# Second-layer window attention by two quarters in two row groups, and both layers interleaved by steps of two units in one order by tile shape

**Profiler page.** One profiled execution on the slowest core, in us unless ns is written; L12 is line 12 of the kernel. 1 busy time (PEld: TensorE's weight loads), 2 busy tenths in 40 slices (PEclk: granted clock), 3 DMA queues, 4 the chain that ended last, 5 costly groups with the idle time before them and its releaser, 6 DMA issues. The chain is left out here.

```text
span 4615.8 us, 94522 instructions
## 1 busy us (share of the span) xinstructions
PE 4000.8 (87%) x36073; PEld 2636.8 (57%) x36073; DVE 2704.9 (59%) x6367; ACT 2324.1 (50%) x5518; POOL 1272.6 (28%) x1743
## 2 busy tenths in 40 slices
PE   4889899888988989899888998989899888998976
PEld 2556565565655556565565665556565565665654
DVE  4556575565756656566565756656566565756543
ACT  2546455454555646455464555646455464554621
POOL 2232322223222232322323232232322323223110
PEclk9999999999999999999999999999999999999975
DMA  2000000000000000000000000000000000000000
GB/s 61 1 6 2 8 2 1 9 2 8 2 3 7 1 9 2 8 2 1 9 2 8 2 3 7 1 9 2 9 2 1 9 2 8 2 1 6 1 3 3
DMA packets 32382, 25.72 MB, mean 6 GB/s; under 512 B 4368, under 2 KB 30544, under 8 KB 31856
## 3 DMA queue, kind: packets, MB, share of 16 engines
q1 hardware_dynamic: 31856, 18.72, 1.4%
HBM read 14.52 MB, written 4.19 MB: 4 GB/s over the span
## 5 line engine op out<-in xcount | busy, mean ns | idle before, releaser
L555 ACT ACTIVATE ATT<-PS,NMX 128x512 f32<-128x512 f32 x1024 | 703.5, 687 | 1152.6 <-DVE NMX L753 1150.3
L753 DVE TENSOR_REDUCE NMX<-PS 128x1 f32<-128x512 f32 x1024 | 689.6, 684 | 745.5 <-PE PS L996 736.1
L996 PE MATMUL PS<-QKT 64*128 64x512 f32 x2048 | 612.9, 679 | 207.2 <-ACT ATT L555 116.2
L1004 PE MATMUL PS<-ID,ATT 128*128 128x128 f32 x4096 | 674.2, 289 | 104.8 <-ACT ATT L555 64.3
L1004 PEld LDWEIGHTS PS<-ID,ATT 128*128 128x128 f32 x4096 | 453.0, 144 | 423.7 <-issue 271.1
L1027 PE MATMUL PS<-ATT,VE 128*64 128x128 f32 x8192 | 579.5, 285 | 7.4 <-ACT ATT L562 5.8
L1027 PEld LDWEIGHTS PS<-ATT,VE 128*64 128x64 f32 x8192 | 453.9, 140 | 97.3 <-issue 84.1
L562 ACT ACTIVATE ATT<-PS 128x512 f32<-128x512 f32 x800 | 471.3, 591 | 56.7 <-PE PS L1004 52.4
L1138 PEld LDWEIGHTS PS<-KP,QP 32*64 32x64 f32 x8192 | 292.1, 138 | 317.9 <-ACT WATT L630 210.1
L485 POOL COPY RECB<-REC 128x512 f32<-128x512 f32 x128 | 78.4, 612 | 1243.0 <-DVE REC L758 1243.0
L1138 PE MATMUL PS<-KP,QP 32*64 32x64 f32 x8192 | 364.0, 230 | 60.0 <-ACT WATT L630 24.0
(11 more groups left out here) (196 smaller groups left out, 6404.4 us busy)
## 6 DMA issues: line engine op xcount, KB each, us to landing
X<-in_x SPq DMA_DIRECT2D x32, 256.0 KB, 2.9
out<-X1B SPq DMA_DIRECT2D x16, 256.0 KB, 2.2
WQKV<-in_wqkv SPq DMA_DIRECT2D x1, 768.0 KB, 4.7
WG<-in_wg_t SPq DMA_DIRECT2D x1, 576.0 KB, 6.0
WU<-in_wu_t SPq DMA_DIRECT2D x1, 576.0 KB, 7.1
WD<-in_wd_t SPq DMA_DIRECT2D x1, 576.0 KB, 7.1
WO<-in_wo_t SPq DMA_DIRECT2D x1, 512.0 KB, 5.3
W<-in_w SPq DMA_DIRECT2D x2, 256.0 KB, 3.7
```

Of the source, the lines that this page charges most:

```text
L555: act.activation(PR[:, u % NP, :], PS[:, plan.bank("scores", u), :], ACT.Exp, bias=NMX[:, u:u + 1], accum_out=SUM[:, u:u + 1]).then_inc(s. ...
L753: dv.tensor_reduce(NMX[:, u:u + 1], PS[:, plan.bank("scores", u), :], AX.X, ALU.max, negate=True).then_inc(s.neg_max, 1)
L996: pe.matmul(PS[:, banks[half], :], QKT[rows, g % 2, j % 2, t * P:(t + 1) * P], QKT[rows, g % 2, 2, :], start=True, stop=True).then_inc(s.s ...
L1004: last = pe.transpose(PS[:, bank, k * P:(k + 1) * P], PR[:, v % NP, k * P:(k + 1) * P], ID[:, :])
```

**Old kernel.**

- median of 3 runs: 4609.9 us (4609.53 to 4616.12)
- profiled execution: its own time, span: 4617.72 us, 4615.8 us
- PE busy, weight loads: 4000.8 us (87%), 2636.8 us (57%)
- DVE, ACT, POOL busy: 2704.9 us (59%), 2324.1 us (50%), 1272.6 us (28%)
- TensorE clock granted, mean: 0.955
- PE waits of a score pair for an exponential: 116.2 us in 103 waits

**Task.**

```python
xn = layernorm(x)                                   # layer 0
s = attention(xn)         # 16 heads of 64, 4 key/value heads, rms norm, rope, full softmax, @ Wo.T
g = silu(moe(xn))         # 16 experts, top 4 out of 2 of 4 groups, and a shared expert
x = x + s * g
xn = layernorm(x)                                   # layer 1
s = block(xn)             # layernorm, attention of 16 heads of 8 in windows of 64 tokens that start
                          # every 32 and are blended where they overlap, projection, layernorm, GELU MLP
g = silu(ffn(xn))         # operands quantised to FP4 in blocks of 16, then dequantised
x = x + s * g
```

**Patch.** A step now holds two units of layer 0, and the whole of a step's work stands in one order on each engine. On TensorE that is: layer 1's small scores, layer 0's scores, the transposes of the step before, sums, turned queries and keys, projections, layer 1's transposes and value products, layer 0's value products. The window attention takes two quarters at a time, whose scores are issued in turn to two groups of 32 rows and land in two banks. The engines' orders, bank rotation, and positions of the other work are restated in steps. The five matmuls at the end of a pass are left out. Blank lines and some parts of the diff that only restate positions are cut.

```diff
@@ -82,22 +77,23 @@
-LAG_T, LAG_O = 2, 4
+STEPS = UNITS // 2
+LAG_T, LAG_O = 1, 2
 PU = 2 * NT
-SUMS = {PU * j + PU + 1: j for j in range(H // 2)}
+GS_ = GU // 2
+SUMS = {NT * j + NT + 1: j for j in range(H // 2)}
+CTXT = {NT * j + NT - 1 + LAG_O + 1: j for j in range(H // 2)}
 NP = 4
-WARM_END = 5
-TAIL = UNITS
-NORM = TAIL + 2
-MOE = {TAIL + 2 + c: c for c in range(NCH + 1)}
-NEXT = TAIL + 2 + NCH + 1
-PROJ = {GU * (g - 1) + at: NT * g + t for g in range(1, KV) for t, at in enumerate((3, 6, 9, 11))}
+TAIL = STEPS
+NORM = TAIL + 1
+MOE = {TAIL + 1 + c: c for c in range(NCH + 1)}
+NEXT = TAIL + 1 + NCH + 1
+PROJ = {GS_ * (g - 1) + at: NT * g + t for g in range(1, KV) for t, at in enumerate((1, 2, 3, 4))}
 PROJ_NEXT = {NEXT + t: NT * KV + t for t in range(NT)}
-CTXT = {2 * NT * j + 2 * NT - 2 + LAG_O + 1: j for j in range(H // 2)}
 DOWN = {NEXT: (0, 1), NEXT + 1: (2, 3)}
 OUTP = {NEXT + 2: (0, 1), NEXT + 3: (2, 3)}
 LOGIT = NEXT + 3
-ROUTE = (17, 28, 33, 44, 49)
+ROUTE = (8, 14, 16, 22, 24)
 SLOTS_A = NEXT + NT + 3
@@ -108,21 +104,21 @@
         self.main, self.ahead = main, ahead
         self.proj = {**(PROJ if main else {}), **(PROJ_NEXT if ahead else {})}
-        self.turn = {n + (4 if p < NT * KV else 3): p for n, p in self.proj.items()}
+        self.turn = {n + (2 if p < NT * KV else 3): p for n, p in self.proj.items()}
         self.before = NT if main else NT * KV
         self.uses = uses = []
         for n in range(SLOTS_A):
-            if n in self.proj:
-                uses.append(("proj", self.proj[n]))
-            if main and n < UNITS and n % 2 == 0:
-                uses += [("scores", n), ("scores", n + 1)]
-            if main and 0 <= n - LAG_T < UNITS:
-                uses.append(("probs", n - LAG_T))
+            if main and n < STEPS:
+                uses += [("scores", 2 * n), ("scores", 2 * n + 1)]
+            if main and 0 <= n - LAG_T < STEPS:
+                uses += [("probs", 2 * (n - LAG_T)), ("probs", 2 * (n - LAG_T) + 1)]
             if main and n in SUMS:
                 uses.append(("sums", SUMS[n]))
             if n in self.turn:
                 uses.append(("turned", self.turn[n]))
-            if main and n == TAIL + 1:
+            if n in self.proj:
+                uses.append(("proj", self.proj[n]))
+            if main and n == TAIL:
                 uses.append(("weights", 0))
             if main and n in MOE:
                 uses += [("gate", MOE[n]), ("up", MOE[n])]
@@ -402,20 +400,18 @@
             n = 0
             while layer0 is not None or layer1 is not None:
-                said = next(layer0, OVER) if layer0 is not None else OVER
-                if said == OVER:
-                    layer0 = None
-                windows = layer1 is not None and 0 <= n - WINDOWS < QTRS + 2
-                if said == MID and not windows:
+                if n < STEPS and layer1 is not None and next(layer1, OVER) == OVER:
+                    layer1 = None
+                if layer0 is not None:
+                    said = next(layer0, OVER)
+                    if said == OVER:
+                        layer0 = None
+                if layer1 is not None and n < STEPS and next(layer1, OVER) == OVER:
+                    layer1 = None
+                if layer0 is not None and said == MID:
                     next(layer0)
-                if layer1 is not None:
-                    said1 = next(layer1, OVER)
-                    if said == MID and windows:
-                        next(layer0)
-                    if said1 == MID:
-                        next(layer1)
-                    if said1 == OVER:
-                        layer1 = None
+                if layer1 is not None and n >= STEPS and next(layer1, OVER) == OVER:
+                    layer1 = None
                 n += 1
@@ -534,6 +530,13 @@
                                 if plan.main:
                                     act.wait_ge(s.up_psum, NCH + 1)
                                 act.activation(XNT[:, :], PS[:, plan.bank("xn", 0), :], ACT.Copy).then_inc(s.xt_ready, 1)
+                            i = n if plan.main else -LAG_O - 1
+                            for u in (2 * i, 2 * i + 1) if 0 <= i < STEPS else ():
+                                act.wait_ge(s.neg_max, u + 1)
+                                if u >= NP:
+                                    act.wait_ge(s.pt_psum, u - NP + 1)
+                                act.activation(PR[:, u % NP, :], PS[:, plan.bank("scores", u), :], ACT.Exp,
+                                               bias=NMX[:, u:u + 1], accum_out=SUM[:, u:u + 1]).then_inc(s.exp_done, 1)
                             if n in plan.proj:
                                 p = plan.proj[n]
@@ -547,25 +550,20 @@
                                     act.wait_ge(s.pv_psum, GU // 2 * (g - 1))
                                 act.activation(VE[:, g % 2, p % NT, 0:DH], PS[:, bank, GH * DH:GW], ACT.Copy)\
                                     .then_inc(s.v_ready, 1)
-                            u = n if plan.main else -LAG_O - 1
-                            if 0 <= u < UNITS:
-                                act.wait_ge(s.neg_max, u + 1)
-                                if u >= NP:
-                                    act.wait_ge(s.pt_psum, u - NP + 1)
-                                act.activation(PR[:, u % NP, :], PS[:, plan.bank("scores", u), :], ACT.Exp,
-                                               bias=NMX[:, u:u + 1], accum_out=SUM[:, u:u + 1]).then_inc(s.exp_done, 1)
-                            v = u - LAG_T
-                            if 0 <= v < UNITS and evac_on_act(v):
-                                act.wait_ge(s.pt_psum, v + 1)
-                                if v >= NP:
-                                    act.wait_ge(s.pv_psum, (v - NP) // 2 + 1)
-                                act.activation(PT[:, v % NP, :], PS[:, plan.bank("probs", v), :], ACT.Copy)\
-                                    .then_inc(s.pt_by_act, 1)
+                            i = n - LAG_T if plan.main else -LAG_O - 1
+                            for v in (2 * i, 2 * i + 1) if 0 <= i < STEPS else ():
+                                if evac_on_act(v):
+                                    act.wait_ge(s.pt_psum, v + 1)
+                                    if v >= NP:
+                                        act.wait_ge(s.pv_psum, (v - NP) // 2 + 1)
+                                    act.activation(PT[:, v % NP, :], PS[:, plan.bank("probs", v), :], ACT.Copy)\
+                                        .then_inc(s.pt_by_act, 1)
                             if plan.main and n in SUMS:
                                 k = SUMS[n]
                                 act.wait_ge(s.sums_psum, k + 1)
                                 act.activation(CXT[:, k, :], PS[:, plan.bank("sums", k), :], ACT.Copy)\
                                     .then_inc(s.sums_copied, 1)
+                            yield MID
                             if n in plan.turn:
                                 p = plan.turn[n]
@@ -618,17 +616,19 @@
                             yield
                         yield
                         yield
-                        for q in range(QTRS + 2):
-                            if q < QTRS:
+                        for q in range(PAIRS + 3):
+                            if q < PAIRS:
                                 act.wait_ge(s.s1_sub, q + 1)
-                                act.activation(PX[:, q % 2, :, :], PX[:, q % 2, :, :], ACT.Exp).then_inc(s.p1_exp, 1)
+                                act.activation(PX[:, q % 2, :, :, :], PX[:, q % 2, :, :, :], ACT.Exp)\
+                                    .then_inc(s.p1_exp, 1)
+                            yield
                             v = q - 1
-                            if 0 <= v < QTRS:
+                            if 0 <= v < PAIRS:
                                 act.wait_ge(s.p1t_psum, v + 1)
                                 if v >= 2:
                                     act.wait_ge(s.o1_psum, v - 1)
-                                act.activation(PTS[:, v % 2, :, :],
-                                               PS[:, BL1[v % 2], 0:2 * P].rearrange("p (j q) -> p j q", q=P),
+                                act.activation(PTS[:, v % 2, :, :, :],
+                                               PS[:, b2_, :].rearrange("p (r j q) -> p r j q", r=2, q=P),
                                                ACT.Copy).then_inc(s.p1t_ready, 1)
                             yield
@@ -747,8 +747,13 @@
                             if plan.ahead and n == NORM + 1:
                                 dv.wait_ge(s.ln_rstd, 1)
                                 normed(0, X, XN).then_inc(s.ln_done, 1)
-                            u = n if plan.main else -LAG_O - 1
-                            if 0 <= u < UNITS:
+                            if plan.main and n in CTXT:
+                                k = CTXT[n]
```

(193 more changed lines are left out.)

12 lines of the change are left out of this document (5 added, 7 removed).

**Effect.** Run time went up by 1.5%.

The changed kernel takes 4680.47 us (median of 4 runs, 4675.71 to 4690.14) against 4613.01 us: 1.0149 times the time before, 95% interval 1.0127 to 1.0170. It is slower by 1.5%, 67 us.

A forecast was written before the change was run, and what follows sets the result against it. TensorE was taken to set the pace where second-layer windows run beside first-layer attention; +5, -4 and -4 us sum to -3 us on fifteen passes, about -45, giving 4565 us, taken as 4560, range 4400 to 4690.

The forecast's parts named there:

- The waits themselves: Window steps: sums, turned or projections wait for a bank of the same step's scores; 111 against 106 us, +5 a pass.
- a saving of 0.3 us a step: Small scores in window steps: two row groups at once may shorten them, counted as 0.3 us a step.
- Outside the windows, about 4 us less a pass: Outside the window stretch: the two exponentials no longer have an eviction between them, about -4 us a pass.
- The five matmuls, 4 us less a pass: End of a pass: five filler matmuls, 4.46 us that seem to delay the barrier, are left out; -4 us.
- the two terms outside the windows: No eviction between the exponentials, about -4 us a pass, and the five filler matmuls left out, -4.
- the window term: Steps with second-layer windows beside first-layer attention: 111 against 106 us, +5 us a pass.
- The other side: Slower case: longer stalls in twelve steps and TensorE's clock low for longer at pass starts, about 4700 us; chance 0.37.

**Why the prediction was wrong.**

It forecast 4560 us, faster, and the kernel took 4680 us, slower by 1.5%. The main cause of the outcome: sums, turned queries and projections ask for a PSUM bank that the same step's exponentials must free, and the new order puts them right behind the transposes, so TensorE waited 398 us there for exponentials, where before it waited 37 us, its clock fell in the waits, and the 21 us that the regrouped work saves TensorE in a window stretch (busy 80.9 us with the waits out of the way, 101.9 us before) were more than paid away. With these three alone moved behind the rest of the step on TensorE the kernel took 4301 us, 379 us less than the changed kernel and 6.7% less than before.

- **The waits themselves**: foreseen as a mechanism, bank and releaser included. The window stretch (from a pass's first small score to its last) was forecast 5 us longer a pass and came out 4.1 us longer (111.4 against 107.3 us). That agreement is luck, for errors of both signs lie in it. The prediction reckoned the small scores of two quarters with a saving of 0.3 us a step; they took 0.69 us for two quarters against 0.68 us for one, a saving of 0.6 to 0.7 us. It reckoned the first bank to come free 3.3 us after the scores began, the second 4.05 us; in one pass of the changed kernel (eleven steps from 2026 us on) the first of these uses in a step came 3.1 to 4.7 us after them, 4.0 us in the mean. It had left out that VectorE comes late out of the rotary products of the step before and, in some steps, divides the windows' results and multiplies the context (1.2 us) ahead of the maxima. And its sum does not add up: 3.3 or 4.05 us until the bank is free and 3.2 us of work behind it make steps of 6.5 and 7.25 us, not the 6.9 and 7.7 it went on with; with these the sixteen steps come to 105.6 us, no loss at all.
- **The clock in the window stretch**: not in the sum. A fall of the clock was named only for the start of a pass. The granted clock fell inside the stretch, from 0.991 to 0.882; behind a wait of 2.56 us it was 0.50, and a projection took 1.65 instead of 0.91 us. With repeated transposes filling part of the waits the clock stayed at 1.000 and the time fell by 165 us although work was added. That is at least what the fall cost. The Trainium skill, "TensorE: Matmul & The Clock Gate", Part 1, says that the default state is throttled and activity releases the throttle; these rows agree in direction.
- **Outside the windows, about 4 us less a pass**, as no eviction would stand between two exponentials: mis-sized. The stretch ahead of the windows gave 1.3 us, the one behind them lost 0.7 us. Behind them the same waits act: with the three uses moved, that stretch went from 67.2 to 62.8 us. Ahead of them the move gave nothing (44.5 against 42.6 us), and why the term fell short there stays open.
- **The five matmuls, 4 us less a pass**: the step that failed outright. That they delayed the barrier was read rightly for the kernel before, where in the pass looked at they ended 3.8 us behind all other work. But the prediction took the rest of the pass's end to stay where it was. In the changed kernel layer 1 ends the pass, 8.5 us behind layer 0, where before it was done 6.1 us ahead of it. By the code its windows take 38 turns instead of 34, which the prediction did not count; that this is the whole reason was not shown. So the last stretch of a pass, from layer 0's last value product to the next pass, grew, from 60.0 to 63.6 us, and with the five put back the kernel took 4680.3 us, the same. With layer 1's second quantisation done whole, six turns less, the stretch fell to 58.3 us and the time to 4604.7 us.
- **What the number missed by**: the two terms outside the windows, forecast at -8 us a pass, came to +3.0 (-1.3 + 0.7 + 3.6): 11 us a pass, 165 us on 15 passes. The last pass gave 31 us of it back and the window term 13 us (4.1 instead of 5 us a pass), which leaves about the 120 us between forecast and result.
- **Left out**: the last pass, layer 1 alone, gained 31 us from two quarters at once (126.9 against 157.8 us). It hides part of the 105 us lost in the 15 passes that hold both layers (7.0 us each).
- **The other side** was named as stalls half a microsecond longer and a clock that starts each pass low, 4700 us. The time was near. The first half is borne out in direction (4.0 against 3.3 us, above), the second not: the granted clock from pass start to the first small score is 0.870 after and 0.878 before.

What stays open: the clock's fall and the waits were not taken fully apart, since the filler that kept the clock up may itself lengthen some waits. An order of VectorE with the maxima first was not tried, nor the kernel before without its five matmuls. And no run parts the 21 us that TensorE saves among the two row groups, the larger groups and the grouping by shape.

**What to carry to other kernels.**

Grouping matmuls by tile shape saves little per transition (about 0.1 us here), and it can take away the work that stood between a result and the next request for its buffer. Before merging steps, write the sequence of bank requests beside the order of work, and for each request ask what frees its bank and how much of the engine's own work lies in between; put requests that depend on this step's results last. And work that ends a stage gives back, when it is left out, only what lies between it and the work that ends next: look at what the other engines still do there, and whether the change itself moves it back.

**What the runs showed of the hardware.**

Thirty-two matmul instructions of 32 rows by 64 columns, in two row groups and two column halves, took 0.69 us where sixteen in one row group took 0.68 us: the second row group's products and weight loads added 0.01 us. Eight transposes take 0.93 us from their start to that of a next group of their own tile shape (1103.20 to 1104.13, with the three uses moved last) and 1.02 us to one of another (2167.02 to 2168.04 in the kernel after): the change of shape cost about 0.1 us there. The Trainium skill, "TensorEngine Tiling (Array Packing)", Key Properties, says that a change of tiling mode drains TensorE; these rows fit that and give it a size, but do not show the drain itself. Behind a wait of 2.56 us in the kernel after the granted clock was 0.50 from 2057 to 2067 us, and groups of matmuls took nearly twice their time. And work added to a waiting TensorE made a kernel faster: 2496 transposes more, 165 us less.
